# Graph network on one core: the ends of a block's four tiles five steps apart instead of six

## The edit

Only the list that says after which step of the next block a tile's end begins is changed. The products of the four tiles come after steps 2, 7, 12 and 17; the gated sums in steps 9, 14, 19 and 24 (before: 9, 15, 21, 27), the residuals in 11, 16, 21 and 26 (11, 17, 23, 29) and the normalisations in 13, 18, 23 and 28 (13, 19, 25, 31). Logits of one tile no longer fall in the same step as the normalisation of the tile before. The transfers of `xe` and of the results are issued by positions that follow from the same list.

```diff
-EPI = [2, 8, 14, 20]
+EPI = [2, 7, 12, 17]
 LOGITS, GATES, GATED, TANH, RESIDUAL, NORMED = 5, 6, 7, 8, 9, 11
```

## The computation

```python
deg = jnp.maximum((adj != 0).astype(jnp.float32).sum(-1), 1.0)
x = _layernorm(x + layer0(x, adj, deg), axis=-1)       # relu((dinv*(adj+I)*dinv @ x + x) @ W + b)
x = _layernorm(x + layer1(x, adj), axis=-1)

# layer1, with adj_a = adj_b = adj
type_sum = adj @ x
attn_a = sigmoid(concat([type_sum, x], 1) @ Wa.T + ba)   # attn_b alike, with Wb and bb
h = x @ W_sa
scores = (h @ a_sa[0, :Hd])[:, None] + (h @ a_sa[0, Hd:])[None, :]
e = where(adj != 0, exp(-leaky_relu(scores, 0.01)), 0.0)
x_a = (e / (e.sum(1, keepdims=True) + 1e-05)) @ h
x_b = adj @ (x @ W_gcnb) + b_gcnb
return sigmoid(attn_a * x_a + attn_b * x_b)
```

## Where the time went without the edit

| | |
|---|---|
| time of the profiled execution | 1004.53 us, its span 1002.7 us |
| mean granted TensorE clock | 0.988 of full speed |
| busy: PE, DVE, ACT, POOL | 950.5, 864.0, 691.0, 499.8 us |
| `em` on DVE (L893) | 256 of 744 ns on the mean |
| `elo` on DVE (L902) | 256 of 1019 ns on the mean |
| sum of `em` on POOL (L519) | 184 of 1476 ns on the mean |
| products of a step on PE (L1193 to L1208) | ten in each step, five groups of 512 |

### Its profile

The page is one execution under the profiler, slowest core; times in us unless marked ns, Lnnn a source line. Parts: engine busy times, 40 slices in busy tenths (PEclk is TensorE's granted clock), DMA queues, the critical chain, the costliest instruction groups (busy, mean ns, idle before and its releaser), DMA issues. The chain is left out here.

```text
span 1002.7 us, 18364 instructions
## 1 busy us (share of the span) xinstructions
PE 950.5 (95%) x4490; PEld 782.4 (78%) x4490; DVE 864.0 (86%) x1702; ACT 691.0 (69%) x1266; POOL 499.8 (50%) x547
## 2 busy tenths in 40 slices
PE   4889999999999989999999999999999999999993
PEld 3668888888888768888788788788878878878873
DVE  5488888888888978799799889979979989997986
ACT  6767666666663658776767777777777777777751
POOL 1233233223322657565656656656656665656661
PEclk9999999999999999999999999999999999999997
DMA  9999989888873344543344333333323334232421
GB/s 334 320 346 301 362 259 282 267 278 268 271 220 121 105 147 185 200 137 119 141 166 148 110 117 123 112 137 109 138 99 132 114 111 140 102 141 107 146 67 49
DMA packets 54042, 176.37 MB, mean 176 GB/s; under 512 B 6354, under 2 KB 20466, under 8 KB 45170
## 3 DMA queue, kind: packets, MB, share of 16 engines
q1 hardware_dynamic: 54002, 175.94, 52.2%
HBM read 159.12 MB, written 16.79 MB: 175 GB/s over the span
## 5 line engine op out<-in xcount | busy, mean ns | idle before, releaser
L519 POOL TENSOR_TENSOR acc<-acc,em 128x512 f32<-128x512 f32 x184 | 271.6, 1476 | 182.6 <-DVE w L956 82.4
L1103 PE MATMUL bank<-X,af 128*128 128x512 f32 x1024 | 261.0, 404 | 5.6 <-DVE X L744 4.8
L902 DVE TENSOR_TENSOR elo<-em,ehi 128x512 fp32r<-128x512 f32 x256 | 260.7, 1019 | 0.0
L893 DVE SCALAR_TENSOR_TENSOR em<-bank,qsr,af 128x512 f32<-128x512 f32 x256 | 190.6, 744 | 56.5 <-ACT bank L655 53.6
L1103 PEld LDWEIGHTS bank<-X,af 128*128 128x128 f32 x1024 | 187.9, 191 | 43.4 <-issue 5.6
L655 ACT ACTIVATE bank<-slB,nsr 128x512 f32 (+1 forms) x256 | 175.1, 684 | 53.8 <-DVE em L893 51.6
L651 ACT ACTIVATE af<-adjw 128x512 fp32r (+1 forms) x256 | 161.0, 629 | 65.6 <-PE bank L1194 61.5
L1193 PE MATMUL bank<-af,xs 128*128 128x512 f32 x512 | 202.2, 395 | 2.6 <-DVE otA_lo L911 2.6
L1204 PE MATMUL bank<-ehi,xs 128*128 128x512 f32 x512 | 201.7, 394 | 3.0 <-ACT ehi L664 2.6
L1205 PE MATMUL bank<-ehi,xs 128*128 128x512 f32 x512 | 200.7, 392 | 0.0
L1194 PE MATMUL bank<-af,xs 128*128 128x512 f32 x512 | 200.2, 391 | 0.0
(11 more groups left out here) (97 smaller groups left out, 1044.4 us busy)
## 6 DMA issues: line engine op xcount, KB each, us to landing
raw<-in_adj_dram SPq DMA_DIRECT2D x128, 512.0 KB, 5.1
xs<-x_parts SPq DMA_DIRECT2D x64, 1024.0 KB, 4.8
x_parts<-x1p SPq DMA_DIRECT2D x32, 256.0 KB, 5.7
xe<-x_parts SPq DMA_DIRECT2D x32, 256.0 KB, 3.6
X_in<-in_x_dram SPq DMA_DIRECT2D x8, 512.0 KB, 8.7
xres<-in_x_dram SPq DMA_DIRECT2D x32, 128.0 KB, 4.0
adj_spill<-adjw SPq DMA_DIRECT2D x2, 2048.0 KB, 8.5
adjw<-adj_spill SPq DMA_DIRECT2D x2, 2048.0 KB, 9.7
```

What stands on the lines that cost most here:

```text
L519: pool.tensor_tensor(acc[:, :], acc[:, :], em[:, k % EM_SLOTS, :], ALU.add).then_inc(s_rs, 1)
L893: dve.scalar_tensor_tensor(out=em[:, k % EM_SLOTS, :], in0=e1x[:, :], scalar=qsr[:, col:col + 1], in1=af[:, k % AF_SLOTS, :].bitcast(F32), ...
L902: dve.tensor_tensor(elo[:, (k - 1) % EH_SLOTS, :], em[:, (k - 1) % EM_SLOTS, :], ehi[:, (k - 1) % EH_SLOTS, :].bitcast(F32), ALU.subtract) ...
L1103: ins = pe.matmul(bank[i][:, :], af0[:, unit, j * P:(j + 1) * P], X[:, unit * JU + j, :], start=(unit == 0 and j == 0), stop=(unit == UNIT ...
```

## Timing with the edit

New time over old: 1.0019, so close to no change.

| | before | after |
|---|---|---|
| time, median of 12 runs each | 1003.44 us (1001.93 to 1004.39) | 1005.39 us (1003.36 to 1006.98) |
| ratio | | 1.0019, 95% interval 1.001 to 1.0028 |
| time of the profiled execution, its span | 1004.53, 1002.7 us | 1005.78, 1004.0 us |
| mean granted TensorE clock | 0.988 | 0.991 |
| busy: PE, DVE, ACT, POOL | 950.5, 864.0, 691.0, 499.8 us | 951.3, 866.2, 689.5, 500.3 us |

The account below looks back on a forecast made before the run. TensorE and VectorE were taken to bound each block in turn. The vanished 7.9 us wait mostly returns and new product waits are mostly absorbed, leaving 2.8 us saved through less contention: 1001.0 us, range 995.5 to 1005.0.

Parts of the forecast that it names:

- VectorE bounds the block from the first gated sum on, and the early steps have room: Second layer: VectorE full from the first gated sum, losing 0.73 us of lead per tile; earlier it waits, once 2.39 us.
- TensorE's wait for GpSimd's last sum goes and gives next to nothing: Block's end: seven waits, 7.9 us in all, should nearly go, but most should come back.
- a longer wait for the low part: Block's end: where most of the 7.9 us should return, as VectorE does the same work in another order.
- the last tile's products would wait 0.8 us and that most of it would be absorbed: Last tile of each block: products wait some 0.8 us, mostly where TensorE would have waited later anyhow.
- The way to 1011.6 us: Slower case: waits of 0.8 us and 0.3 us not absorbed, seven times 1.1 us; slower by over 0.2% had chance 0.18.
- the moved sums of GpSimd would save 0.4 us a block: VectorE's steps, stretched by GpSimd's sums: less contention saves 0.4 us in each of seven blocks, 2.8 us.

## Review

### Why the prediction was wrong

The prediction was 1001.0 us (995.5 to 1005.0) with faster by over 0.2% as the likeliest side. The measured medians are 1005.39 us after and 1003.44 us before, ratio 1.0019 (1.001 to 1.0028).

The main cause of the measured time: VectorE, which sets the pace from a block's first gated sum to the low parts of its sums, takes 63.28 us for that part instead of 62.90 us, in each of seven blocks, 2.7 us in all. Three of its steps left the tile work (the gates, sums and normalisations of a block's four tiles), where a step cost it 1.65 us, and now stand bare, with no tile work among them, behind the last normalisation, where three cost 5.33 us. Against this, the part of a block ahead of the first gated sum, where TensorE sets the pace, took 1.07 us less over the seven blocks in the two profiles, as TensorE's clock no longer fell there. What remains is 1.66 us in the profiles and 1.95 us in the medians.

- **That VectorE bounds the block from the first gated sum on, and the early steps have room: right.** The early part stayed at 19.4 us at the full clock while the late part grew. An operation of 0.43 us added to VectorE late in every block lengthened each by 0.27 us; the same operation added early cost nothing.
- **That TensorE's wait for GpSimd's last sum goes and gives next to nothing: right, but the time came back elsewhere.** The 7.9 us of that wait vanished and the kernel did not become faster. The prediction let them come back as a longer wait for the low part; that wait did not grow (2.6 us before, 2.3 us after). They came back as 7.3 us of waits ahead of the tile products and 2.9 us of waits for `elo`. With the wait went two falls of TensorE's clock, which had lengthened the parts behind them by 1.07 us in the profile before; the prediction had no term for this.
- **That the last tile's products would wait 0.8 us and that most of it would be absorbed: right, the size a little low.** They waited 1.08 us in the block whose rows were read, 7.3 us in seven blocks. With these products one step later the wait vanished and the period stayed at 82.71 us, the time moving to waits for `elo`. The way to 1011.6 us that the prediction named, where such waits add up, did not happen.
- **That the moved sums of GpSimd would save 0.4 us a block: this step failed.** What VectorE does from the first gated sum to the low parts came out 0.38 us dearer in another order. The estimate was given without a row for its size, and it counted only what the sums stretch. That did not shrink: the 25 `elo` of this part (VectorE's second operation of a step, which a sum of GpSimd stretches) take 28.6 us before and 28.7 us after, the normalisations 5.53 us in both. The other 0.28 us is a wait that the prediction did not have: ScalarE's exponential has a single bank, so it and `em`, VectorE's first operation of a step, wait for each other, and a bare step takes 1.75 us even with a short `elo`. Inside the tile work VectorE has other operations to do meanwhile, and no such wait stands there. At the block's end this round trip and the stretched `elo` (1.71 us a step) stand side by side. Shortening GpSimd's sums alone in the changed kernel gave 0.12 us between step 29 and the low part, halving the exponentials alone 0.22 us, and both together 0.80 us.

The 0.38 us are shown to lie in the late part, and the trade of 4.95 us for 5.33 us is read from the two traces. With the sums shortened and the exponentials halved in both kernels, three more bare steps cost 5.05 us against 4.92 us for three inside the tile work. So 0.25 of the 0.38 us go with the two limits, and the other 0.13 us is open: the cuts did not relieve the two kernels alike.

With the tile ends started two steps sooner at the old spacing the kernel took 998.45 us where the kernel before took 1007.49 us, and with the stages behind the products one more step sooner 994.76 us beside 1006.6 us. This is the gain that was there to be had in the same list of positions: the first gated sum's place decides how many steps run at TensorE's pace with VectorE waiting, the spacing only how VectorE's own work is ordered.

### What to carry to other kernels

Where two engines bind in turn within a loop, cut the period at the points where the lead passes from one to the other and ask in which part the change acts; a wait of the busiest engine in a part that another one sets can vanish, 7.9 us here, and the kernel become slower all the same. Work spread among the steps of a full engine is worth leaving where it hides a round trip between engines, and it is the start of the spread work, in the part where that engine has room, that is worth moving. Two limits that stand side by side each look nearly free of cost when only one is relieved (0.12 and 0.22 us here, 0.80 us together), so relieve both before either is ruled out.

### What the runs showed of the hardware

Three VectorE operations met GpSimd's sums in three ways. `elo`, which reads two tensors in the on-chip memory, takes 0.68 us alone and 1.0 to 1.5 us beside a sum. The normalisation, one tensor in the on-chip memory, takes 0.41 us with the sums cut and 1.38 us beside one. `em`, which reads a PSUM bank and one tensor, takes 0.74 us either way. A sum itself takes 1.3 to 1.8 us. The Trainium skill, "GPSIMD Engine Reference", section 8 (Key points), says that GpSimd shares its memory interfaces with VectorE and contends with operations that read two tensors there or run in a two-port mode. The trace agrees for `elo` and does not show which mode the normalisation ran in.

TensorE's granted clock fell from 2.4 to 1.2 GHz at block ends where TensorE had waited 1.12 us for GpSimd's last sum, and a matmul of 512 columns, 0.39 us before, then took 0.63 us. It fell at two such ends of six in each of three traces, and at none of these ends in the thirteen traces without the wait.
